# Small attention: three epilogue jobs of TensorE made in halves of 256 columns, on more key tiles

## The edit

The sums, the output projection and each row tile are made as two halves of 256 columns (for the projection, of two blocks of 128), each half behind the products of another key tile. The sums go from key tile 1 to 1 and 2, the projection from 4 to 5 and 6, a count of the router from 6 to 7. In iterations from 2 on the row tiles are made on consecutive key tiles from 8 on, two for each row tile; before they stood at 7, or at 7, 10 and 13. The one row tile of iteration 0 goes from key tile 12 to 12 and 13. Iteration 1 keeps whole jobs on its former key tiles. What VectorE and ScalarE do stays as it was.

```diff
--- before.py
+++ after.py
@@ -968,6 +968,7 @@
     TURNS = 2
     ACC, EPI = 6, 7
     KEYS, QUERIES = 0, 1
+    HALF = CH // 2
 
     ROUTED = {NI // 2 - 1: 0, NI // 2: 1, NI - 1: 2}
 
@@ -1240,10 +1241,13 @@
                     last = nc.tensor.transpose(ps[:, bank, i * P:(i + 1) * P], xn[:, c % 2, i, :], k.ident[:])
                 last.then_inc(turned, 1)
 
-            def row_tile(n, bank):
+            def row_tile(n, bank, halves=(0, 1)):
                 side, _, c = tiles[n]
-                nc.tensor.matmul(ps[:, bank, :], w.w_copies[:, side, group_of(n), :], k.xnT[:, c * CH:(c + 1) * CH],
-                                 start=True, stop=True).then_inc(projected, 1)
+                first, behind = halves[0] * HALF, (halves[-1] + 1) * HALF
+                last = nc.tensor.matmul(ps[:, bank, first:behind], w.w_copies[:, side, group_of(n), :],
+                                        k.xnT[:, c * CH + first:c * CH + behind], start=True, stop=True)
+                if behind == CH:
+                    last.then_inc(projected, 1)
 
             def value_tile(c, bank):
                 for i in range(TPC):
@@ -1260,7 +1264,10 @@
                 pe.wait_ge(rows_ready, 2 + c)
                 value_tile(c, EPI)
 
-            def next_rows(n, it):
+            def next_rows(n, it, halves=(0, 1)):
+                if halves[0] == 1:
+                    row_tile(n, EPI, halves)
+                    return
 
                 if it >= 1:
                     pe.wait_ge(x_added, it + 1 if guarded else it)
@@ -1271,7 +1278,7 @@
                 if it - 1 in ROUTED:
                     pe.wait_ge(second.counts_read, ROUTED[it - 1] + 1)
                 pe.wait_ge(rows_ready, n)
-                row_tile(n, EPI)
+                row_tile(n, EPI, halves)
 
             def score(out, it, h, kt, last):
                 rows = slice(W * h, W * (h + 1))
@@ -1304,19 +1311,24 @@
                                             probs[:, n % PROBS, h % 2, :], start=(kt == 0), stop=(kt == NT - 1))
                 last.then_inc(pv_done, 1)
 
-            def sums(it):
+            def sums(it, halves=(0, 1)):
 
 
                 pe.wait_ge(acc_copied, it + 1)
-                nc.tensor.matmul(ps[:, EPI, :], w.sum_row[:], weighted[:], start=True, stop=True).then_inc(sums_done, 1)
-
-            def project(it):
+                for i in halves:
+                    cols = slice(i * HALF, (i + 1) * HALF)
+                    last = nc.tensor.matmul(ps[:, EPI, cols], w.sum_row[:], weighted[:, cols], start=True, stop=True)
+                if halves[-1] == 1:
+                    last.then_inc(sums_done, 1)
+
+            def project(it, halves=(0, 1)):
 
                 pe.wait_ge(attended_ready, it + 1)
-                for i in range(TPC):
+                for i in range(halves[0] * TPC // 2, (halves[-1] + 1) * TPC // 2):
                     last = nc.tensor.matmul(ps[:, EPI, i * P:(i + 1) * P], attended[:, i * P:(i + 1) * P],
                                             w.wo[:, place_of(it)[1], :], start=True, stop=True)
-                last.then_inc(out_done, 1)
+                if halves[-1] == 1:
+                    last.then_inc(out_done, 1)
 
             def turn_routed(c, it):
                 pe.wait_ge(routed_ready, c + 1)
@@ -1399,18 +1411,25 @@
                         chunk_values(arriving)
                     if not guarded and it == 0 and kt % TPC == 3 and arriving + 1 < NCH:
                         turn(arriving + 1, EPI)
-                    if not guarded and it > 0 and kt == 1:
-                        sums(it - 1)
-                    if not guarded and it > 0 and kt == 4:
-                        project(it - 1)
-                    if it - 1 in ROUTED and kt == 6:
+
+                    if not guarded and len(made) == 5:
+                        if kt == 1:
+                            sums(it - 1)
+                        if kt == 4:
+                            project(it - 1)
+                        if kt in (6, 8, 10, 12, 14):
+                            next_rows(made[(kt - 6) // 2], it)
+                        continue
+                    if not guarded and it > 0 and kt in (1, 2):
+                        sums(it - 1, (kt - 1,))
+                    if not guarded and it > 0 and kt in (5, 6):
+                        project(it - 1, (kt - 5,))
+                    if it - 1 in ROUTED and kt == 7:
                         count(ROUTED[it - 1], it)
-                    if not guarded and len(made) == 5 and kt in (6, 8, 10, 12, 14):
-                        next_rows(made[(kt - 6) // 2], it)
-                    if not guarded and len(made) == 3 and kt in (7, 10, 13):
-                        next_rows(made[(kt - 7) // 3], it)
-                    if not guarded and len(made) == 1 and kt == (7 if it else 12):
-                        next_rows(made[0], it)
+                    if not guarded and it == 0 and kt in (12, 13):
+                        next_rows(made[0], it, (kt - 12,))
+                    if not guarded and it > 0 and 8 <= kt < 8 + 2 * len(made):
+                        next_rows(made[(kt - 8) // 2], it, (kt % 2,))
                     if it in ROUTED and kt == 11:
                         turn_routed(ROUTED[it], it)
                     if it in ROUTED and kt == 13:
```

## What the kernel has to compute

```python
x = x + 0.5 * ffn0(layernorm(x))      # top-1 routed experts
x = x + attn0(layernorm(x))           # the stage of the change
x = x + 0.5 * ffn0(layernorm(x))
x = x + 0.5 * ffn1(layernorm(x))      # top-2 routed experts
x = x + attn1(layernorm(x))           # 16 heads of width 64
x = x + 0.5 * ffn1(layernorm(x))

def attn0(x):                         # x: 1 x 2048 x 128
    k = v = heads(x @ Wk); q = heads(x @ Wq)          # 16 heads x 8
    attn = softmax((q * s) @ (k * s).T)               # s = 128 ** -0.25
    return merge(attn @ v) @ Wo + bo
```

## The kernel as it stood

| what | before |
|---|---|
| time, median of three runs (lowest to highest) | 1927.95 us (1927.77 to 1928.07) |
| profiled execution: its own time, and its span | 1930.48 us, 1927.7 us |
| mean granted clock of TensorE | 0.959 |
| exponentials of the small attention (L1083, 512 of them) | 476.7 us busy |
| idle time of ScalarE just before them, put down to the scores (L1278) | 27.5 us |
| products with the values (L1303, 2048 records) | 274.4 us busy |
| scores (L1278, 1024 records) | 189.2 us busy |

### Its profile

How to read it: one execution, slowest core, us unless ns; L and a number is a source line. 1 busy time by engine, 2 the same in 40 slices (tenths; PEclk the granted TensorE clock), 3 DMA queues, 4 the chain that set the end, 5 groups by cost and what they waited for, 6 DMA issues and landing times. The chain is left out here.

```text
span 1927.7 us, 33265 instructions
## 1 busy us (share of the span) xinstructions
PE 1773.0 (92%) x13962; PEld 719.8 (37%) x13962; DVE 1097.1 (57%) x1662; ACT 1156.8 (60%) x1328; POOL 85.4 (4%) x95
## 2 busy tenths in 40 slices
PE   1689999999998539799999999999999999999978
PEld 1633333333332527433333333333333333333336
DVE  3064232432124137476767676777777776768776
ACT  1369999999997223555555555555555555555532
POOL 4320000010000130100000000000000000000000
PEclk7889999999999769999999999999999999999989
DMA  7100000000000112000000000000000000000000
GB/s 209 53 15 1 1 1 1 1 12 1 1 1 4 41 32 44 1 2 1 1 2 1 1 2 1 2 1 1 2 1 1 2 1 2 1 1 2 1 2 22
DMA packets 35679, 22.70 MB, mean 12 GB/s; under 512 B 12355, under 2 KB 32334, under 8 KB 35522
## 3 DMA queue, kind: packets, MB, share of 16 engines
q1 hardware_dynamic: 33474, 16.54, 3.3%
q0 software_dynamic: 2048, 3.93, 0.7%
HBM read 13.39 MB, written 7.34 MB: 11 GB/s over the span
## 5 line engine op out<-in xcount | busy, mean ns | idle before, releaser
L1653 ACT ACTIVATE s_a_probs<-banks 128x1024 f32<-128x1024 f32 x512 | 524.3, 1024 | 426.2 <-PE banks L1755 426.2
L1755 PE MATMUL banks<-s_a_q_rows,s_a_k_rows 64*64 64x512 f32 x4096 | 535.0, 593 | 2.1 <-PEq L1472 1.8
L1782 PE MATMUL banks<-s_a_probs,s_a_values 64*64 64x512 f32 x4096 | 533.1, 591 | 0.7 <-DVE s_a_weighted L1694 0.7
L1725 DVE TENSOR_TENSOR s_a_part_sum<-s_a_probs,s_a_part_sum 128x1024 f32<-128x1024 f32 x384 | 452.8, 1222 | 76.2 <-ACT s_a_probs L1653 76.2
L1083 ACT ACTIVATE s_a_probs<-banks 128x1024 f32<-128x1024 f32 x512 | 476.7, 1070 | 27.5 <-PE banks L1278 27.5
L1303 PE MATMUL banks<-s_a_probs,s_a_v_strip 128*32 128x512 f32 x2048 | 274.4, 608 | 0.4 <-ACT s_a_probs L1083 0.2
L1782 PEld LDWEIGHTS banks<-s_a_probs,s_a_values 64*64 64x64 f32 x4096 | 153.7, 133 | 288.5 <-issue 265.3
L1755 PEld LDWEIGHTS banks<-s_a_q_rows,s_a_k_rows 64*64 64x64 f32 x4096 | 150.4, 133 | 260.3 <-issue 248.6
L1278 PE MATMUL banks<-s_a_q_rows,s_a_k_rows 32*128 32x512 f32 x1024 | 189.2, 497 | 1.0 <-ACT s_a_probs L1083 0.6
L1278 PEld LDWEIGHTS banks<-s_a_q_rows,s_a_k_rows 32*128 32x128 f32 x1024 | 82.2, 182 | 217.5 <-ACT s_a_probs L1083 159.6
L1698 DVE RECIPROCAL s_a_inverse<-banks 128x512 f32<-128x512 f32 x32 | 107.4, 3357 | 90.3 <-PE banks L1795 90.3
(11 more groups left out here) (332 smaller groups left out, 1248.1 us busy)
## 6 DMA issues: line engine op xcount, KB each, us to landing
t_w_all<-in_L_ffn_w_dram SPq DMA_DIRECT2D x1, 2048.0 KB, 12.3
x_tokens<-in_L_attn_x_dram SPq DMA_DIRECT2D x4, 256.0 KB, 3.8
t_slot_rows_a<-t_token_rows SPq DMA_DIRECT2D x1, 1024.0 KB, 5.9
t_slot_rows_b<-t_token_rows SPq DMA_DIRECT2D x1, 1024.0 KB, 18.8
t_w_all<-in_L_ffn_w_dram SPq DMA_DIRECT2D x2, 512.0 KB, 6.1
s_t_dispatched_rows_a<-t_slot_rows_a SPq DMA_DIRECT2D x4, 256.0 KB, 3.6
t_expert_rows_a<-s_t_expert_rows_a SPq DMA_DIRECT2D x8, 128.0 KB, 1.8
s_t_dispatched_rows_b<-t_slot_rows_b SPq DMA_DIRECT2D x4, 256.0 KB, 4.0
```

The costliest lines, as they stand in the source:

```text
L1653: nc.scalar.activation(probs[:, n % PROBS, :, :], ps[:, bank:bank + 2, :], ACT.Exp, scale=SCALE)\
L1725: nc.vector.tensor_tensor(part_sum[:, j % 2, :, :], probs[:, (it * NT + j) % PROBS, :, :], other, ALU.add)\
L1755: ins = nc.tensor.matmul(ps[half(c), bank, :], k_rows[half(s), par, kt * P + D * c:kt * P + D * (c + 1)], q_rows[half(s), it % 2, :], star ...
L1782: last = nc.tensor.matmul(ps[half(s), ACC + r, :], values[half(r), pair % 2, j, half(s)], probs[half(r), n % PROBS, s, :], start=(j == 0), ...
```

## Forecast, written ahead of the run

ScalarE was taken to set the pace of the small attention. Savings of 9.2, 3.0, 0.3 and 1 us summed to 13.5 us, less 0.5 us for crowding, giving 1915 us, 8 times in 10 between 1911 and 1920 us.

## On the chip

Change in run time: +0.32%.

The change made the kernel slower: 1933.55 us against 1927.95 us, medians of seven runs each, ratio 1.0032 with a 95% interval of 1.0022 to 1.0042. That is 5.6 us, or 0.3%; the interval stands for about 4.2 to 8.1 us.

A forecast was written before the change was run, and what follows sets the result against it.

The forecast's parts named there:

- the nine single ones: Single row tiles of iterations 6 to 14 in the small attention: cutting them into halves was to save 3.0 us together.
- crowded key tiles around the router's count: Key tiles near the router's count: 0.5 us was taken off the 13.5 us sum of savings for their crowding.
- ScalarE's 47 short waits: Small attention, in 405 us: ScalarE waits 47 times for scores, 0.33 us each, laid to whole jobs on TensorE.
- the ring of scores: Scores made ahead for ScalarE: said to hide about 0.73 us of the 1.06 us TensorE falls behind for a job.
- the forecast gain of 13 us: Whole kernel: savings summed to 13.5 us, less 0.5 us for crowded key tiles, giving 1915 us.
- A half was put at half of 1.06 us: Each half of a job in the small attention was to hold TensorE for 0.53 us.
- a key tile without a job: Small attention: each such key tile was to win back up to 0.44 us of the time TensorE is behind.
- Halves in pairs: Two halves on consecutive key tiles: TensorE 0.62 us behind, under 0.73, so no wait; each job saves 0.33 us.
- The iterations of three row tiles: Iterations 2 to 5: row tiles as six halves in a row, with VectorE's split delaying TensorE; 1 us saved in all.
- The forecast's own count: Iterations 2 to 5: backlog passes 0.73 us in four of six halves; about 0.75 us lost per iteration, against 1.0 before.
- The strongest way to the other side: Rival: changing weights and back costs each half 0.33 us, 47 more waits, about 1943 us; slower was given chance 0.03.

## Looking back

### Why the prediction was wrong

**The main cause: a job that was left where it was.** The forecast counted the row tiles of iterations 7 and 8 among the nine single ones that would save 3.0 us together. It put down nothing for what follows them, and took off only 0.5 us for crowded key tiles around the router's count. But in iterations 7 and 8 a fourth job follows the row tile: at key tile 11 TensorE turns the rows that VectorE normalizes for the next router, and VectorE begins to normalize only when it has split the row tile. Split and normalization are one chain of 6.3 us on VectorE. Before, it ended 0.2 us ahead of the turn; with the row tile ending two key tiles later, TensorE stood still for 3.45 us in each of the two iterations. ScalarE, which sets the pace of the stage, waited 4.83 and 6.14 us there. The two iterations grew by 9.7 us together, more than the measured loss of 5.6 us, because the other iterations gained. Moving the row tile alone to key tile 9 in these two iterations, in the kernel before, cost 10.0 us (1938.59 against 1928.56); moving the turn to key tile 13 in the changed kernel, and the router's gate behind it by one key tile, brought 8.8 us back (1924.71 against 1933.55). That is the step that failed: what VectorE does behind a row tile was followed for the row tiles of iterations 2 to 5, and not for iterations 7 and 8, though the code of the change showed the turn's key tile untouched. Since VectorE was idle for 5.12 us before the split, and its last addition to x stands ahead of that gap, the normalization waited for its place in the program; putting it ahead of the split was not tried.

**The way to the gain was right.** The forecast laid ScalarE's 47 short waits in 405 us to whole jobs of 1.06 us, which the ring of scores cannot hide. The halves bear it out: iterations of three jobs fell from 30.66 to 30.05 us, and ScalarE's listed waits vanish there. With a free key tile between the two halves of a job they fell to 29.4 us.

**Its size was off, in three terms.** Even without the wait the forecast gain of 13 us would not have come: with the turn late the kernel gained 3.9 us. A half was put at half of 1.06 us, 0.53 us. It holds TensorE for 0.63 us (on the changed kernel's timeline, 354.71 to 355.34). A job so has a part of about 2 x 0.63 - 1.06 = 0.20 us that does not shrink with its columns. The ring was taken to hide 0.73 us, from listed waits of 0.33 us. An iteration without any loss takes 29.4 us, as the run with a free key tile between the halves shows, so a whole job really cost (30.66 - 29.4) / 3 = 0.42 us, and the ring hides 1.06 - 0.42 = 0.64 us. A single half just fits into that. And a key tile without a job, put at 0.44 us of time won back, wins back about 0.40: at ScalarE's pace it takes TensorE 1.83 us, and behind a job 1.43. So a second half at once leaves TensorE 0.63 - 0.40 + 0.63 = 0.86 us behind, 0.22 us too much. That is the measured (30.05 - 29.4) / 3 = 0.22 us for a pair. Halves in pairs thus save 0.20 us a job, and not 0.33 us; with a free key tile between them they save the whole 0.42 us. With the halves so apart in iterations 6 and 9 to 15, and the turn late, the kernel took 1920.29 us.

**The iterations of three row tiles.** The forecast saw that VectorE's split would hold TensorE about 0.25 us before the second and the third row tile; the trace shows 0.29 us. It still forecast a gain of some 0.9 us for each of these four iterations, sums and projection included, and they grew by 0.1 us. In six halves on end no key tile is free. The forecast's own count with the measured terms loses 0.22 us at each of the five later halves and 0.29 us more at two of them, 1.7 us in place of the 0.75 forecast; with 0.22 us each for the sums and the projection that is 2.1 us, near the measured 31.6 - 29.4 = 2.2 us. This was worked out from the trace and not tried by itself.

**The strongest way to the other side was another.** The rival was a fixed wait of 0.33 us for each half, from changing to other weights and back, with a time of 1943 us. The time did rise, but not by it: the same number of halves with the turn late is faster than the kernel before by 3.9 us, and halves with a free key tile between them leave ScalarE no wait in iterations of three jobs.

### What to carry to other kernels

When a job moves to a later slot, follow it to the engine that takes up its result, and from there everything that stands behind in that engine's program, to the next place where anyone waits. Do so in each kind of iteration, and above all in the rare ones: here two of sixteen iterations held nearly the whole loss, and the slack there had been 0.2 us. When work is cut in pieces to fit into a ring's slack, each piece pays its fixed part again, and pieces on consecutive slots add up unless what a slot wins back (here 0.40 us) and the slack together hold the next piece. What a wait costs is better read from the time of an iteration with and without it (0.42 us) than from its listed idle time (0.33 us).

### What the runs showed of the hardware that was not expected

A wait of 3.45 us of TensorE is paid for twice. In iteration 7 the granted clock was 1.00 from 360 to 364 us, up to the wait's end, and 0.57 over the 4 us behind it. In iteration 8 it was 1.00 up to 396 us, 0.84 over the next 4 us with most of the wait in them, and 0.50, the lower level of 1.2 GHz, over the 3 us behind. The products with the values take 1.94 us in place of 1.06 there. In iteration 8 ScalarE waited 4.14 us for the wait itself and 2.0 us behind it (0.66 and 1.34, the second with the gate's job in it). The Trainium skill, "TensorE: Matmul & The Clock Gate", section "What's actually happening", says that the clock has these two levels and that the throttled one is the default, which activity releases; the trace agrees, with 0.50 behind the idle time and 1.00 in the same window of the kernel before.

A half of 256 columns took 0.63 us where 512 columns took 1.06 us, and four of the projection's eight records 0.64 us. Yet two halves right behind one another cost no more than one matmul of 512 columns. Iteration 1 of the changed kernel, whose sums stayed on one key tile, makes them so, and TensorE is back at the scores after 1.07 us:

```profile
152.40 1.13 PE L1320 MATMUL banks<-s_a_weighted,s_a_sum_row 128*128 128x256 f32 x4
153.47 0.51 PE L1285 MATMUL banks<-s_a_q_rows,s_a_k_rows 32*128 32x512 f32 x4
```

So the 0.20 us go with each visit between the products and the scores, and not with each matmul. The Trainium skill, "TensorEngine Tiling (Array Packing)", section "Key Properties", says that a change of the tiling mode drains the engine. The jobs here stand between products of 128*32 and scores of 32*128 while they themselves are 128*128, so each half on a key tile of its own makes such changes again. The rows show the 0.20 us for each visit, but no run separates a drain from the change of weights or other fixed costs.
